# A dense graph layer's weighted node rows as two scaled fp16 parts instead of three bf16 parts

### What does this kernel compute?

```python
e = simi_weight[src_idx]                       # node_vec, 6250 values of about normal(0, 1)
lrelu = lambda x: jnp.where(x > 0, x, 0.2 * x)
a_homo = _edge_softmax(lrelu(e), dst_idx, n)   # exp(logit - segment max) / segment sum
a_hete = _edge_softmax(lrelu(-e), dst_idx, n)
mask = e > 0
w_homo = jnp.where(mask, a_homo, 0.0)
w_hete = jnp.where(mask, 0.0, a_hete)
fsrc = feat[src_idx]
neigh_homo = segment_sum(fsrc * w_homo[:, None], dst_idx, num_segments=n)
neigh_hete = segment_sum(fsrc * w_hete[:, None], dst_idx, num_segments=n)
h_neigh = neigh_homo @ W_homo + b_homo + (neigh_hete @ W_hete + b_hete)
return feat @ W_self + b_self + h_neigh
```

```python
node_vec = -0.00396605 + 0.997609 * jax.random.normal(jax.random.fold_in(_gk, 14), (6250,), jnp.float32)
```

### What does the change do?

Layer 1's weighted rows are scaled by 4096 and stored as two fp16 parts in the same 258 columns. The scale is multiplied in beside `narrow`, and leaves again with the softmax's division. The logits less the maximum are held at 0 or below. The short path is now taken if, for each of the two softmaxes, the largest logit less the smallest is at most 9; before, it was taken if the range of the values was at most 60.

```diff
-SOFT_RANGE = 60.0
+SOFT_RANGE = 9.0
+WEIGH_SCALE = 4096.0
+WEIGH_PIECES = 2
...
-                link_op(nc.vector.tensor_tensor(small[:, 1:2], mem.v_top[:, 0:1], mem.v_top[:, 1:2], ALU.add))
-                link_op(nc.vector.tensor_scalar(mem.narrow[:], small[:, 1:2], SOFT_RANGE, None, ALU.is_le))
+                link_op(nc.vector.scalar_tensor_tensor(small[:, 2:4], mem.v_top[:], SLOPE, mem.v_top[:],
+                                                       ALU.mult, ALU.max))
...
+                nc.vector.tensor_scalar(spread[:, 0:1], mem.v_top[:, 1:2], -1.0, None, ALU.mult)
+                link_op(nc.vector.tensor_scalar(spread[:, 1:2], mem.v_top[:, 0:1], -1.0, None, ALU.mult))
+                link_op(nc.vector.scalar_tensor_tensor(spread[:], spread[:], SLOPE, spread[:], ALU.mult, ALU.max))
+                link_op(nc.vector.tensor_tensor(spread[:], small[:, 2:4], spread[:], ALU.subtract))
+                link_op(nc.vector.tensor_tensor(spread[:, 0:1], spread[:, 0:1], spread[:, 1:2], ALU.max))
+                link_op(nc.vector.tensor_scalar(mem.narrow[:], spread[:, 0:1], SOFT_RANGE, None, ALU.is_le))
                 link_op(nc.vector.tensor_scalar(small[:, 0:1], mem.narrow[:], -float(GROUPS), float(GROUPS),
                                                 ALU.mult, ALU.add))
                 nc.vector.tensor_copy(mem.passes[:, 0:1], small[:, 0:1])
...
 def split_pieces(nc, dve, pieces, values, rest, link, done):
...
-    for k in range(PIECES):
+    for k in range(len(pieces)):
...
-        if k < PIECES - 1:
+        if k < len(pieces) - 1:
...
-        pieces = sb("pieces", [P, WINDOWS, PIECES, 2 * D + 2], BF16)
+        pieces = sb("pieces", [P, WINDOWS, WEIGH_PIECES, 2 * D + 2], F16)
...
-                nc.vector.tensor_tensor(logits[:], logits[:], mem.shift[:], ALU.subtract).then_inc(exp_in, 1)
+                nc.vector.tensor_tensor(logits[:], logits[:], mem.shift[:], ALU.subtract).then_inc(chain, 1)
+                dve.wait_ge(chain, 3)
+                nc.vector.tensor_scalar(logits[:], logits[:], 0.0, None, ALU.min).then_inc(exp_in, 1)
                 dve.wait_ge(weights_made, 1)
-                nc.vector.tensor_scalar(weights[:], weights[:], mem.narrow[:], None, ALU.mult).then_inc(chain, 1)
-                dve.wait_ge(chain, 3)
+                nc.vector.tensor_scalar(weights[:], weights[:], mem.narrow[:], WEIGH_SCALE, ALU.mult,
+                                        ALU.mult).then_inc(chain, 1)
+                dve.wait_ge(chain, 4)
...
-                done = split_pieces(nc, dve, [pieces[:, k, e, :] for e in range(PIECES)], weighted[:], weighted[:],
+                done = split_pieces(nc, dve, [pieces[:, k, e, :] for e in range(WEIGH_PIECES)], weighted[:], weighted[:],
                                     chain, done)
```

More of the change, by code:

```diff
@@ L201, in phase_setup @@
         small = sb("small", [P, 4])
+        spread = sb("spread", [P, 2])
         zeros_wide = sb("zeros_wide", [P, TABLE_ROWS // P * (D + 2)])
@@ L371, in _ @@
                                         ALU.logical_shift_right).then_inc(steps_made, 1)
-                link_op(nc.vector.tensor_tensor(small[:, 1:2], mem.v_top[:, 0:1], mem.v_top[:, 1:2], ALU.add))
-                link_op(nc.vector.tensor_scalar(mem.narrow[:], small[:, 1:2], SOFT_RANGE, None, ALU.is_le))
+                link_op(nc.vector.scalar_tensor_tensor(small[:, 2:4], mem.v_top[:], SLOPE, mem.v_top[:],
+                                                       ALU.mult, ALU.max))
+                nc.vector.tensor_copy(mem.shift[:], small[:, 2:4].unsqueeze(1).broadcast_to([P, WINDOWS, 2]))
+                nc.vector.tensor_scalar(spread[:, 0:1], mem.v_top[:, 1:2], -1.0, None, ALU.mult)
[4 more added lines that the diff above has]
+                link_op(nc.vector.tensor_scalar(mem.narrow[:], spread[:, 0:1], SOFT_RANGE, None, ALU.is_le))
                 link_op(nc.vector.tensor_scalar(small[:, 0:1], mem.narrow[:], -float(GROUPS), float(GROUPS),
@@ L377, in _ @@
                 nc.vector.tensor_copy(mem.passes[:, 0:1], small[:, 0:1])
-                link_op(nc.vector.scalar_tensor_tensor(small[:, 2:4], mem.v_top[:], SLOPE, mem.v_top[:],
-                                                       ALU.mult, ALU.max))
-                nc.vector.tensor_copy(mem.shift[:], small[:, 2:4].unsqueeze(1).broadcast_to([P, WINDOWS, 2]))
 def phase_project(nc, mem, name, sources, products, width, finish, prepare=None):
@@ L1478, in _ @@
                                                ALU.is_le, ALU.mult).then_inc(chain, 1)
-                dve.wait_ge(chain, 4)
+                dve.wait_ge(chain, 5)
         def weigh(dve, prepared):
-            done = 4
+            done = 5
             shape = [P, DENSE_CHUNK, D]
```

### What did one profiled run look like?

The page is one execution under the profiler, slowest core; times in us unless marked ns, Lnnn a source line. Parts: engine busy times, 40 slices in busy tenths (PEclk is TensorE's granted clock), DMA queues, the critical chain, the costliest instruction groups (busy, mean ns, idle before and its releaser), DMA issues. The chain is left out here.

```text
span 4808.2 us, 88266 instructions
## 1 busy us (share of the span) xinstructions
PE 3407.8 (71%) x30194; PEld 2893.5 (60%) x30195; DVE 2569.1 (53%) x5513; ACT 1648.5 (34%) x3736; POOL 1795.2 (37%) x1756
## 2 busy tenths in 40 slices
PE   0011004888878259999999647983699999999995
PEld 0011003877867248888888546873377777777774
DVE  3078997656655570000000160115588888888888
ACT  0001001344434154000000020003288888888885
POOL 1037777777760000000000000000266666666663
PEclk9955557999999679999999878996899999999998
DMA  9944333333323323333333227981244444444444
GB/s 350 430 162 164 122 120 101 125 116 120 125 84 125 87 85 92 129 113 112 112 112 119 88 69 242 318 266 28 92 134 134 135 133 134 135 134 133 135 135 100
DMA packets 359293, 679.60 MB, mean 141 GB/s; under 512 B 68901, under 2 KB 270927, under 8 KB 344319
## 3 DMA queue, kind: packets, MB, share of 16 engines
q1 hardware_dynamic: 260190, 323.01, 21.8%
q10 hardware_dynamic: 27394, 234.37, 12.7%
q0 software_dynamic: 71456, 118.57, 9.4%
HBM read 536.86 MB, written 138.88 MB: 141 GB/s over the span
## 5 line engine op out<-in xcount | busy, mean ns | idle before, releaser
L908 PE MATMUL s1n_sums_ps<-weigh_pieces,s1n_blocks 128*128 128x258 bf16 x8550 | 972.9, 276 | 138.7 <-DVEq L1494 129.9
L1282 POOL DMA_INDIRECT s_rows<-b_rows,step_src x888 | 893.0, 1006 | 410.1 <-issue 236.8
L908 PEld LDWEIGHTS s1n_sums_ps<-weigh_pieces,s1n_blocks 128*128 128x128 bf16 x8550 | 839.2, 98 | 272.2 <-DVEq L1494 132.3
L699 POOL DMA_INDIRECT blocks<-b_value,b_place x831 | 849.5, 1022 | 271.2 <-issue 250.9
L759 PE MATMUL b_sums_ps<-m_pieces,b_turned 128*128 128x128 bf16 x8550 | 491.3, 220 | 364.6 <-DVE x_one L688 364.6
L759 PEld LDWEIGHTS b_sums_ps<-m_pieces,b_turned 128*128 128x128 bf16 x8550 | 484.3, 98 | 364.7 <-issue 364.7
L732 ACT ACTIVATE b_turned<-b_turned_ps 128x1024 bf16<-128x1024 bf16 x399 | 336.4, 954 | 982.5 <-PE b_turned_ps L746 781.7
L688 DVE TENSOR_TENSOR x_one<-x_one,b_sums_ps 128x512 f32<-128x512 f32 (+1 forms) x741 | 478.0, 668 | 330.9 <-PE b_sums_ps L759 330.8
L431 ACT ACTIVATE xt<-p_turned 128x128 f32<-128x128 f32 (+2 forms) x200 | 71.2, 357 | 1393.3 <-PE p_turned L406 1391.4
L1397 PE MATMUL s_z_ps<-l_nodes,l_acc 128*128 x1776 | 500.9, 405 | 38.0
L1382 PE MATMUL s_z_ps<-w,s_edge 128*128 128x256 f32 x1776 | 468.8, 387 | 73.7 <-issue 41.4
(11 more groups left out here) (217 smaller groups left out, 4053.1 us busy)
## 6 DMA issues: line engine op xcount, KB each, us to landing
blocks<-zeros ACTq DMA_DIRECT2D x57, 1600.0 KB, 38.9
b_blocks<-blocks ACTq DMA_DIRECT2D x57, 1600.0 KB
s1n_blocks<-blocks SPq DMA_DIRECT2D x114, 800.0 KB, 6.0
s_edge<-edge_attr SPq DMA_DIRECT2D x888, 64.0 KB, 2.2
b_keys<-key_rows SPq DMA_DIRECT2D x104, 512.0 KB, 3.8
s_blocks<-blocks SPq DMA_DIRECT2D x57, 800.0 KB, 6.3
s_blocks<-blocks ACTq DMA_DIRECT2D x57, 800.0 KB, 8.2
s_rows<-b_rows,step_src POOLq DMA_INDIRECT x888, 2.9
```

The lines of the kernel that those rows point to most:

```text
L699: pool.indirect_dma_start(flat, bass.IndirectOffsetOnAxis(ap=place[:, t:t + 1], axis=0), value[:, t:t + 1], None).then_inc(placed[b % 4], 16)
L908: last = nc.tensor.matmul(sums_ps[j % SUM_SLOTS][:], blocks[:, j % BLOCK_SLOTS, k, :], pieces[:, k, e, :], start=(k == 0 and e == 0), stop ...
L1282: pool.indirect_dma_start(rows[:, u, :], None, mem.b_rows, bass.IndirectOffsetOnAxis(ap=mem.step_src[:, STEPS * g + u:STEPS * g + u + 1], ...
```

### What were the times without the change?

| what | value |
|---|---|
| time, median of 3 runs | 4822.44 us (4819.18 to 4822.81) |
| span of the profiled execution | 4808.2 us |
| PE busy | 3407.8 us (71%) |
| DVE busy | 2569.1 us (53%) |
| ACT busy | 1648.5 us (34%) |
| POOL busy | 1795.2 us (37%) |
| HBM traffic | 141 GB/s over the span |

### What happened to the run time?

The edit saved 6.8% of the run time.

| what | before | after |
|---|---|---|
| time, median | 4820.81 us (4817.57 to 4822.81, 4 runs) | 4493.99 us (4492.55 to 4498.81, 4 runs) |
| ratio to the kernel before, 95% interval | | 0.9321 [0.9308, 0.9334] |
| profiled span | 4808.2 us | 4493.5 us |
| layer 1's dense stage, first to last matmul | 1698.1 to 2707.6: 1009.5 us | 1704.0 to 2387.6: 683.6 us |

The time fell by 326.8 us; 328 were forecast. The stage that was changed is 325.9 us shorter. The two profiled spans differ by 314.7 us only, since outside the stage the one of before is 3798.7 us long and the one after 3809.9.

The account below looks back on a forecast made before the run. The prediction took TensorE to bound the changed stage. Its terms, 301 us for the 54 windows plus 28 for the start minus 1 for added work, made 328 us less, to 4494 us, between 4482 and 4515 us.

Parts of the forecast that it names:

- The 54 target windows that follow one another: Layer 1's dense stage, windows run one after another: 54 x 50 matmuls fewer at 111.6 ns, 301 us gone.
- the slack of the row loads: Row loads and stores share one queue, but rows have three windows of slack; 5 to 20 us lost if it fails.
- The start: First three windows follow VectorE preparing ten chunks: one cast and one subtraction less per chunk, 30 us, counted as 28.
- The fp16 rows: Fp16 rows against bf16 blocks could be slower, 5 to 20 us, but layer 2 runs that form at 276 ns.
- Block loads: Could become the limit as windows shrink from 16.7 to 11.2 us, DMA share 0.33 to about 0.5; 5 to 20 us.
- The clock: The granted clock could fall below 1.00 in parts, giving back 5 to 20 us.
- The long path: Spread above 9 would run the edge loops, 1303 us, bringing the time to at least 5800 us; chance about 1%.
- The added minimum: Added by the change; with the few narrow operations of the setup it costs about 1 us.
- the narrow operations of the setup: A few operations in the setup; together with the added minimum they cost about 1 us.

### Why was the prediction right, and where some of its reasons were not?

**The main cause.** The kernel is 326.8 us faster because layer 1's dense stage, 325.9 us shorter in the traces, multiplies and prepares two parts instead of three. With three fp16 parts, everything else of the change left in, the time was 4828.06 us, 1.0004 [0.9995, 1.0014] of the kernel before. So neither the format nor the scale carries a part that can be seen. The matmuls are the larger share: with three parts prepared and two multiplied the kernel took 4523.38 us, with two prepared and three multiplied 4786.55 us, against 4824.75 us of the kernel before beside them.

**The 54 target windows that follow one another, forecast at 301 us, gave 296.3.** The forecast took 2700 matmuls away at 111.6 ns, the steady rate of a stretch in which TensorE was busy all the time at a granted clock of 1.00 (its 2.4 GHz level). The rate held: 1791 matmuls in 200 us after, 1792 before. The Trainium skill, page "TensorE: Matmul & The Clock Gate", section "Wait — 56ns, not 53.3ns?", puts the spacing of back-to-back matmuls at the full clock at the columns over 2.4 GHz plus about 2.5 ns. By that rule an estimate for 258 columns is 110.0 ns; the trace has 111.6, so it agrees within 1.5%.

**One reason that failed is the slack of the row loads.** The prediction said that the row loads and stores share the one queue but have three windows of slack, and its sum has nothing for them. Three windows shrank from 50 to 33.5 us, and the first row load waits for the seven carried windows to be added in by scatters, one after another, of which the last was issued 31 us after the joining of the carried windows' sums began. SyncE issued nothing for 33.6 us, the next block load stood behind, and TensorE waited 4.54 us that the kernel before does not have. That is nearly all of the 4.7 us by which the windows fell short of their term. SyncE had stood for 33.8 us in the kernel before too, without a wait of TensorE. The slack has to hold the load behind as well: in the changed kernel the row load went out 34.6 us after the joining began, TensorE had work for 37.8 us, and the blocks issued behind it arrived only after 42.3 us. With the row loads issued one window later this wait was gone, but 2.72 us of waiting for the first row addition took its place, the windows were 1.4 us shorter, and the time was not lower (4494.26 us). The order was the cause of the block wait, and the chain of scatters is the limit behind it.

**The start, forecast at 28 us, gave 32.3.** The start is the preparing of the ten chunks, with three target windows following VectorE. The prediction counted one cast and one subtraction less in each chunk, 30 us, and took 2 us off because TensorE also has a third less to do, which is no reason for a smaller gain. From the first cast to the first finished window the start took 99.0 us before and 66.7 us after. The chunks came every 9.45 us before and every 6.38 us after, which makes 30.7 us over ten. The other 1.7 us is TensorE's work on the last chunk, which nothing covers: 6.82 us at a granted clock of 0.75 before, 5.15 us at 0.67 after. From the first matmul the start is 91.2 us before and 61.6 us after; with two parts prepared and three matmuls made it was 61.9 us, with three prepared and two multiplied 89.5 us. So VectorE sets the pace, and TensorE's share counts in the last chunk alone. The length of that chunk goes with the clock: with the row loads issued one window later its 30 matmuls ran at 1.00 and took 3.51 us.

**What was feared and did not come.** The fp16 rows run at the rate of the bf16 rows: 1792 matmuls in 200 us with three fp16 parts too. The prediction rested this on a mean duration of 276 ns, which overlaps the next matmul and is no rate; the count in a stretch is what shows it. Block loads did not become the limit in the steady stretch: the DMA share rose to 0.49, where 0.5 was forecast, and TensorE was busy all the time. The clock stayed at 1.00 there. The long path was not taken. The added minimum took 0.21 us, and the narrow operations of the setup 1.7 us instead of 1.0, near the 1 us allowed for both.

**The sum hides two errors that cancel.** The windows gave 4.7 us less than forecast and the start 4.3 us more, so that from the first cast to the last matmul the kernel is 328.6 us shorter. The rest of the program differs between executions by more than either error. A total within 1 us of the forecast is partly luck; the two terms, checked each against its own stretch, are the evidence.

### What carries over to other kernels?

Where one engine is busy without a gap, count the instructions that go and price them by the rate of the stretch, instructions over time, and not by the mean duration of one: here 111.6 ns against a mean of 276 ns. When a stage gets faster, list everything in it that does not, such as a chain of scatters of some 33 us, and compare it, together with the transfer that stands behind it, with the slack counted in the new, shorter windows. If a queue issues in program order, one item that waits holds up the loads behind it, even at a DMA share of 0.5.

### What was not expected of the hardware?

TensorE's steady rate went with the order in which it read the rows. With the parts read straight on through memory it took 111.6 ns for 258 columns (1791 or 1792 matmuls in 200 us, bf16 or fp16, two parts or three). When one of three matmuls repeated the same rows it took 111.0 ns (1802), and when one of two skipped a stored third part 110.7 ns (1807), all at a granted clock of 1.00. Per repeat or skip that is (111.6 - 111.0) x 3 = 1.8 ns and (111.7 - 110.7) x 2 = 2.0 ns, so about 2 ns for each place where the next rows do not directly follow the last. Over the 2700 such places of the windows it makes some 5 us, which is what the kernel with a repeated matmul was faster in its windows (912.8 against 918.3 us). With the skipped part the windows were only 3.8 us shorter (618.2 against 622.0 us), and in the first 50 us behind the wait for blocks the granted clock was lower, 0.95 against 0.97. Why a break in the addresses should help was not tried, and stays open.
